# Attention by halves of the tokens, with the first half's later layers beside the second half

## The diff under test

Attention goes in eight steps: four pairs of heads for tiles 0 and 1, then the four pairs for tiles 2 and 3. A step has 4 `row_max`, a transpose of 2 tiles of maxima, and `score_b` with two 256-column matmuls on the queries in place of one of 512; an exponential still takes 1024 elements. The first half's weighted values, tail and layer norm are placed between the steps of the second half. The first FFN layer goes by halves: the first half's stands right behind the scores, the second half's behind expert tile 1. The second half's tail is placed between the matmuls of expert tiles 0 and 1. Logits and routing are done twice, for two tiles each; the first half's routing uses tanh in place of exp. The 18 matmuls on zeros of the tail are gone. The copy of the maxima into the queries moves from VectorE to ScalarE, a rounding copy of the biases too; adding `bo` moves to GpSimd, the copy of `sel` becomes a transfer, the key rows of ones are loaded, and some of the key-stacking transfers are issued by GpSimd. `experts_by_part` is what `first_tile` was, now used for tiles 0 and 2. The core of the diff:

```diff
-EXP_ORDER = [[(0, 0), (0, 1), (1, 0), (1, 1)]] * (PAIRS - 1) + [[(0, 0), (1, 0), (0, 1), (1, 1)]]
...
+STEPS = 2 * PAIRS
+UNITS = 4 * STEPS
 A_LEAD = 3
 STACK_DMAS = 3
-def build(nc, x, adj, early, late, rows, bd, b2, chunks, out):
+POOL_HEADS = (4, 5, 6)
+PV_BANK = {(0, 0): 7, (0, 1): 7, (1, 0): 6, (1, 1): 7}
+OT_BANK = {(0, 0): 7, (0, 1): 7, (1, 0): 6, (1, 1): 7}
+AT_BANKS = [7, 6]
+OP_BANKS = [7, 7]
+XT2_BANKS = [7, 6]
+H0_BANKS = [[0, 1, 2, 3], [6, 7, 3, 2]]
+LG_BANKS = [3, 4]
+LG_BACK = [2, 4]
+TILE_BANK = [4, 0, 2, 0]
...
-        def a_step(p, i):
-            return divmod(i, 2) if p == 0 else (i % T, i // T)
+        def a_unit(n):
+            k, i = divmod(n, 4)
+            hf, p = divmod(k, PAIRS)
+            if k == 0:
+                return hf, p, i // 2, i % 2
+            return hf, p, 2 * hf + i % 2, i // 2
         def half_cols(i):
...
+            def exponentials(g):
+                hf, h = divmod(g, H)
+                act.wait_ge(S["sb_mm"], g + 1)
+                if hf:
+                    act.wait_ge(S["pv1"], h // 4 + 1)
+                b = 2 + 2 * (g % 2)
+                nc.scalar.activation(big[:, 2 * h:2 * h + 2, :], ps[:, b:b + 2, :], ACT.Exp, scale=DH ** -0.5)\
+                    .then_inc(S["exp1"], 1)
+            def outputs_copy(hf, gg):
...
+            exponentials(1)
+            max_into_queries(1)
+            values_copy(1)
+            exponentials(2)
+            max_into_queries(2)
+            exponentials(3)
+            mask_copy(1)
+            for k in range(2, STEPS):
+                if k == 5:
+                    outputs_copy(0, 1)
+                if k == 6:
+                    attended_copy(0)
+                exponentials(2 * k)
+                if k + 1 < STEPS:
+                    max_into_queries(k + 1)
+                if k == 3:
+                    outputs_copy(0, 0)
+                if k == 4:
+                    act.wait_ge(S["ld_bd"], 16)
+                    nc.scalar.copy(bd_st[0:2 * BLOCK, :], bd_sb).then_inc(S["bd_hi"], 1)
+                if k == 7:
+                    rows_high(0)
+                exponentials(2 * k + 1)
             act.wait_ge(S["warmed"], 1)
             nc.scalar.activation(warm[:, :], warm[:, :], ACT.Gelu).then_inc(S["warmed"], 1)
-            act.wait_ge(S["pv1"], 4)
-            act.wait_ge(S["o_tr"], 1)
-            for i in range(2):
-                nc.scalar.copy(o_sb[:, half_cols(i)], ps[:, 7, half_cols(i)]).then_inc(S["o_copied"], 1)
...
+            hidden_first(0, 0)
+            outputs_copy(1, 0)
+            hidden_first(0, 1)
+            hidden_first(0, 2)
+            outputs_copy(1, 1)
+            hidden_first(0, 3)
+            logits_copy(0)
+            high_part(13)
+            high_part(14)
+            attended_copy(1)
+            logits_function(0)
+            for c in range(15, 19):
+                high_part(c)
+            rows_high(1)
             for c in range(KT):
-                act.wait_ge(S["h0_mm"], c + 1)
...
+            for n in range(4, UNITS):
+                row_max(n)
+                if n % 4 == 3:
+                    negate_max(n // 4)
+                if n == 27:
+                    normalise(0, 0)
+                if n == 28:
+                    normalise(0, 1)
+            first_rows(0)
+            first_rows_normed(0)
             nc.vector.tensor_scalar(lone[:, :], mx[:, :, 0], LEAST_MAX, None, ALU.is_lt).then_inc(S["lone_made"], 1)
-            for half in range(2):
-                normalise(1, half, half)
...
+            def first_routing(hf):
+                tiles, some = range(2 * hf, 2 * hf + 2), tiles_of(hf)
+                dve.wait_ge(S["lg0_tr"], hf + 1)
+                lg = ps[:, LG_BACK[hf], 0:4 * E].rearrange("p (t e) -> p t e", t=2)
+                logits_top(lg[:, :, 0:E], r_("bg0"), lg[:, :, E:2 * E], tiles)
+                nc.vector.tensor_tensor(prob[:, some, :], logit[:, some, :], top[:, some, 0:1].to_broadcast([P, 2, E]),
+                                        ALU.subtract).then_inc(S["lg0_shift"], 1)
+                top_numbers(tiles)
+                dve.wait_ge(S["lg0_act"], hf + 1)
+                if hf == 0:
+                    then(nc.vector.tensor_scalar(logit[:, some, :], prob[:, some, :], -1.0, 1.0, ALU.mult, ALU.add))
+                    then(nc.vector.reciprocal(logit[:, some, :], logit[:, some, :]))
+                    then(nc.vector.scalar_tensor_tensor(out=prob[:, some, :], in0=prob[:, some, :], scalar=1.0,
+                                                        in1=logit[:, some, :], op0=ALU.add, op1=ALU.mult))
+                then(nc.vector.tensor_reduce(psum_[:, some], prob[:, some, :], AX, ALU.add))
+                one_hot(oh, 0, some)
+                then(nc.vector.reciprocal(prec[:, some], psum_[:, some]))
+                last = nc.vector.tensor_tensor(gate[:, some, 0:E], oh[:, some, :], prec[:, some].unsqueeze(2)
+                                               .to_broadcast([P, 2, E]), ALU.mult)
+                last.then_inc(S["gate0"], 1)
+                dve.wait_ge(S["gate0"], hf + 1)
             def combine(t, half):
                 dve.wait_ge(S["gm2"], 2 * t + half + 1)
                 for e in range(half * EH, (half + 1) * EH):
                     ins = nc.vector.scalar_tensor_tensor(
...
+            first_routing(0)
+            first_rows(1)
+            combine(0, 0)
+            first_rows_normed(1)
+            combine(0, 1)
+            first_rows_low(1)
+            rows_centred(0)
+            hidden_low(1, 0)
+            combine(1, 0)
+            rows_normed(0)
+            hidden_low(1, 1)
+            hidden_low(1, 2)
+            hidden_low(1, 3)
+            combine(1, 1)
+            rows_centred(1)
+            bound(0)
+            first_routing(1)
+            combine(2, 0)
+            rows_normed(1)
+            combine(2, 1)
+            rows_centred(2)
+            bound(1)
+            combine(3, 0)
+            rows_normed(2)
+            bound(2)
+            combine(3, 1)
+            rows_centred(3)
...
+                    if p == 0:
+                        pe.wait_ge(S["mt_made"], hf + 1)
+                if k == 0:
+                    if i == 0:
+                        pe.wait_ge(S["pr_lo"], PROJ_NO["q"] + 1)
+                        pe.wait_ge(S["v_made"], 1)
+                    if i == 2:
+                        pe.wait_ge(S["pr_lo"], PROJ_NO["q0b"] + 1)
+                elif c == 0:
                     pe.wait_ge(S["exp1"], g - 1)
-                b = 2 + 2 * (g % 2) + n % 2
-                mm(ps[:, b, :], identb[:, :], maskT[:, n, :], stop=False)
-                last = mm(ps[:, b, :], k_st[:, h, tok(n)], q_st[:, p, :], start=False)
-                if n % 2:
+                b = 2 + 2 * (g % 2) + c
+                mm(ps[:, b, :], identb[:, :], maskT[:, 2 * c:2 * c + 2, half_cols(hf)], stop=False)
+                for r in range(2):
+                    last = mm(ps[:, b, half_cols(r)], k_st[:, h, tok(2 * c + r)], q_st[:, p, half_cols(hf)], start=False)
...
-                    if n < PAIRS * 2 * T:
-                        score_a(n // (2 * T), n % (2 * T))
-                    score_b(p, i)
-                    if (p, i) in ((2, 0), (2, 2)):
-                        weighted_values(0, i // 2)
-                    if (p, i) == (2, 6):
-                        outputs_back(0)
-            for half in range(2):
-                weighted_values(1, half)
-            keep_warm(3, 6)
-            for i in range(2):
-                pe.wait_ge(S["o_copied"], i + 2)
-                for t in (2 * i, 2 * i + 1):
-                    last = nc.tensor.transpose(ps[:, i, tok(t)], o_sb[:, tok(t)], ident)
-                last.then_inc(S["o_tr"], 1)
-            keep_warm(3, 6)
...
-                pe.wait_ge(S["at_copied"], i + 1)
-                for t in (2 * i, 2 * i + 1):
-                    last = mm(ps[:, 4 + i, (t % 2) * P:(t % 2 + 1) * P], xT[:, tok(t)], l_("wo"))
...
+            woven = {(1, 3): [(mask_back, (1,))],
+                     (2, 3): [(weighted_values, (0, 0, 0))], (3, 0): [(weighted_values, (0, 0, 1))],
+                     (3, 1): [(weighted_values, (0, 0, 2))], (3, 2): [(weighted_values, (0, 0, 3))],
+                     (4, 2): [(weighted_values, (0, 1, 0)), (weighted_values, (0, 1, 1))],
+                     (4, 3): [(weighted_values, (0, 1, 2)), (weighted_values, (0, 1, 3))],
+                     (5, 1): [(outputs_back, (0,))], (6, 0): [(attended_back, (0,))],
+                     (6, 2): [(project_out, (0,))], (7, 2): [(rows_back, (0,))]}
+            for k in range(1, STEPS):
+                for i in range(4):
+                    if i == 3 and k + 1 < STEPS:
+                        negmax_rows(k + 1)
+                    n = 4 * (k + 1) + i + A_LEAD
+                    if n < UNITS:
+                        score_a(n)
+                    score_b(k, i)
+                    for step, args in woven.get((k, i), ()):
```

(85 more changed lines are left out.)

712 lines of the change are left out of this document (366 added, 346 removed).

## What the kernel has to compute

```
def gnn0(x_n, h_neigh, adj, Wq, bq, Wk, bk, Wv, bv, Wo, bo, E):      # 8 heads of 16
    msg = h_neigh[None] + E[adj]
    q = (x_n @ Wq.T + bq);  k = (msg @ Wk.T + bk);  v = (msg @ Wv.T + bv)
    scores = where(adj == 0, -1e9, einsum(q, k) / sqrt(16))
    attn = where(adj == 0, 0, softmax(scores))                       # over 512 neighbours
    return einsum(attn, v) @ Wo.T + bo
def ffn0(x_n, W1, b1, Wg, bg, Wd, bd):                               # top 1 of 8 experts
    H = gelu(x_n @ W1 + b1)                                          # 512 x 512
    probs = softmax(H @ Wg + bg);  assign = argmax(probs)
    return sum over e of where(assign == e, probs[:, e] * (H @ Wd[e] + bd[e]), 0)
x = x + gnn0(layernorm(x), ...)
x = x + ffn0(layernorm(x), ...)
x = x + cosine_attention(layernorm(x), adj, Wq1, Wk1)                # layer 1
x = x + top2_of_8_experts(layernorm(x), ...)
```

## Baseline

| | before |
|---|---|
| median of 3 runs | 167.48 us (167.4 to 168.79) |
| profiled execution | 168.07 us |
| its span in the trace | 166.3 us |
| TensorE matmul busy | 154.4 us (93%), 760 instructions |
| VectorE busy | 121.5 us (73%), 320 |
| ScalarE busy | 89.2 us (54%), 163 |
| GpSimd busy | 77.1 us (46%), 84 |
| granted TensorE clock | full in all 40 slices |
| stages in the trace | scores and exponentials 12 to 55 us, tail 55 to 62.6, first FFN layer to 65.2, logits and experts to 97, second layer from there |

### One profiled run, no edit

How to read it: one execution, slowest core, us unless ns; L and a number is a source line. 1 busy time by engine, 2 the same in 40 slices (tenths; PEclk the granted TensorE clock), 3 DMA queues, 4 the chain that set the end, 5 groups by cost and what they waited for, 6 DMA issues and landing times.

```text
span 166.3 us, 2344 instructions
## 1 busy us (share of the span) xinstructions
PE 154.4 (93%) x760; PEld 103.7 (62%) x764; DVE 121.5 (73%) x320; ACT 89.2 (54%) x163; POOL 77.1 (46%) x84
## 2 busy tenths in 40 slices
PE   7988779899989989999799988989999999999992
PEld 2434445453532539858587747848878788888781
DVE  4658998994499484509999661373899699998962
ACT  3362518882578305938021446715894986876800
POOL 8999980389999551486933232030000033113330
PEclk9999999999999999999999999999999999999999
DMA  5984324996005850000000000000000000000002
GB/s 175 338 280 112 73 63 87 334 332 244 0 0 152 288 198 0 4 0 0 0 2 0 0 0 0 4 0 0 0 4 0 0 0 2 0 6 0 0 0 63
DMA packets 6700, 11.48 MB, mean 69 GB/s; under 512 B 1048, under 2 KB 2080, under 8 KB 6688
## 3 DMA queue, kind: packets, MB, share of 16 engines
q1 hardware_dynamic: 6048, 10.97, 20.5%
q10 hardware_dynamic: 640, 0.36, 0.8%
HBM read 9.89 MB, written 0.26 MB: 61 GB/s over the span
## 4 chain that ended last, share of the span: by engine, by line
PE 70%; DVE 17%; issue 4%; ACT 3%; POOL 3%; POOLq 1%; DVEq 0%
PE ps L1003 65%; DVE ps L719 6%; POOL root L364 1%; DVE q_st L735 1%; PE ps L1062 1%; DVE x L853 1%; POOL o_sb L389 1%; ACT big L622 1%; POOLq L99 1%; DVE mx L719 1%; DVE oh L830 1%; DVE gate L844 1%; DVE negm L728 1%; ACT big L500 1%; DVE stats L670 1%
## 5 line engine op out<-in xcount | busy, mean ns | idle before, releaser
L389 POOL TENSOR_TENSOR o_sb<-o_sb,part 128x512 f32<-128x512 f32 x6 | 8.3, 1388 | 41.0 <-DVE part L962 41.0
L622 ACT ACTIVATE big<-ps,early_sb 128x512 f32<-128x512 f32 x32 | 20.8, 683 | 8.5 <-PE ps L1003 8.4
L719 DVE CUSTOM_DVE_ANT_0 ps<-ps,mask 128x512 f32<-128x512 f32 x32 | 22.0, 702 | 4.1 <-PE ps L1003 4.0
L500 ACT ACTIVATE big<-ps 128x1024 f32<-128x1024 f32 x16 | 16.2, 1026 | 11.3 <-PE ps L1003 11.1
L1003 PE MATMUL ps<-q_st,k_st 128*128 128x512 f32 x32 | 17.8, 581 | 0.0
L1003 PE MATMUL ps<-k_st,q_st 96*128 96x512 f32 x32 | 13.9, 449 | 2.4 <-DVE mx L719 2.4
L376 POOL TENSOR_TENSOR w_lo<-w_raw,w_hi 128x512 fp32r<-128x512 f32 x12 | 15.3, 1277 | 1.0
L364 POOL TENSOR_TENSOR root<-base,minus_half 128x2 f32<-128x2 f32 (+2 forms) x9 | 6.3, 697 | 19.0 <-DVE base L681 19.0
L1003 PE MATMUL ps<-idle 128*128 128x512 bf16 x47 | 14.0, 434 | 1.0 <-DVE idle L691 1.0
L1003 PE MATMUL ps<-maskT,identb 128*128 128x512 bf16 (+2 forms) x35 | 13.0, 370 | 1.1 <-DVE q_st L735 0.5
L925 DVE TENSOR_TENSOR w_hi<-big,w_hi 128x512 fp32r<-128x512 f32 x16 | 13.4, 871 | 0.5 <-ACT w_hi L630 0.3
(11 more groups left out here) (244 smaller groups left out, 379.9 us busy)
## 6 DMA issues: line engine op xcount, KB each, us to landing
w_raw<-in_chunks SPq DMA_DIRECT2D x12, 256.0 KB, 5.7
adj_sb<-in_adj SPq DMA_DIRECT2D x4, 256.0 KB, 4.5
big<-in_chunks SPq DMA_DIRECT2D x4, 256.0 KB, 4.3
late_sb<-in_late SPq DMA_DIRECT2D x1, 980.0 KB, 5.0
k_raw<-in_chunks SPq DMA_DIRECT2D x3, 256.0 KB, 4.0
adj_sb<-in_chunks SPq DMA_DIRECT2D x2, 256.0 KB, 6.3
q_raw<-in_chunks SPq DMA_DIRECT2D x2, 256.0 KB, 4.2
early_sb<-in_early SPq DMA_DIRECT2D x1, 387.0 KB, 3.3
```

Source lines behind the costliest of these rows:

```text
L389: nc.gpsimd.tensor_tensor(acc[:, :], acc[:, :], part[:, e % 2, :], ALU.add).then_inc(S["acc_made"], 1)
L500: nc.scalar.activation(big[:, 4 * (h % 4) + 2 * half:4 * (h % 4) + 2 * half + 2, :], ps[:, b:b + 2, :], ACT.Exp, scale=DH ** -0.5).then_in ...
L622: nc.scalar.activation(whole[:, c, :], ps[:, (c + 1) % 4, :], ACT.Gelu, bias=e_("fb1", i, E * KT)).then_inc(S["h_act"], 1)
L719: nc.vector.tensor_tensor_reduce(out=ps[:, n % 2, :], in0=ps[:, n % 2, :], in1=mask[:, t, :], scale=1.0, scalar=-3e38, op0=ALU.add, op1=AL ...
```

## Expected

TensorE was taken to bound the kernel from 30.5 to 55 us, VectorE's row maxima before, VectorE leading late in the expert stage. 6 us forward, about 5 given back, 1 us gained: 166.3 us, range 161.5 to 170.5.

## Measured

New time over old: 1.0757, so slower.

The changed kernel took 180.45 us (median of 4 executions, 180.33 to 180.55), the kernel before, timed beside it, 167.44 us (167.35 to 168.79). The ratio is 1.0757, with a 95% interval of 1.0702 to 1.0811: slower by 13 us. That lies outside the predicted range and on the other side.

A forecast was written before the change was run, and what follows sets the result against it.

The forecast's parts named there:

- The scores end about where they did: Attention front: scores come about 3 us forward, but work woven into a full TensorE leaves their end about unchanged.
- TensorE starts the experts some 6 us earlier: Start of the expert stage: with both gaps filled, TensorE begins the experts some 6 us earlier.
- Six us forward, about five given back: Whole-kernel sum: 6 us forward on TensorE, about 5 given back to the doubled routing and waits around it.
- this tail hides behind the expert tiles: Expert stage: the second half's attention tail hides behind expert tiles 0 and 1.
- the doubled routing: Expert stage: routing is paid twice; with the waits around it, it gives back about 5 us.
- 1 us gained: Whole kernel: the net gain forecast from 6 us forward and about 5 us given back.
- The second routing starts near 86 us: Expert stage: the second half's routing starts only after tile 2, near 86 us.
- the last centred rows come at 97 to 99 us: End of the expert stage: last centred rows at 97 to 99 us, against 98.28 us before.
- 4 us of routing and 9 us of combines: Behind the second routing's start: 4 us of routing, four combines of 1.5 us with statistics between, 9 us together.
- TensorE to idle about 3 us before the second half's FFN layer: Expert stage: first routing ahead of the second half's residual and norm delays its FFN layer, TensorE idling about 3 us.
- the strongest way to a slower time: Expert stage: second half's norm queues behind routing and combine on VectorE, second routing 3 us later, kernel 170.5 us.

## Looking back

### Why the prediction was wrong

**The cause of the 13 us.** The change put new waits into TensorE's stream, the two largest 6.1 and 3.9 us, and in each the clock fell to half and stayed there for some microseconds behind it (granted clock 0.50 from 17 to 23 us and from 102 to 108 us, where the kernel before has full clock throughout). They come from orders of issue: small transfers behind large ones, the normed keys of a tile behind another tile's work on VectorE and on GpSimd, and small VectorE steps under GpSimd's long operations. That these orders are the main cause shows in the kernel that keeps the halves and rearranges them (the transfers, the orders on VectorE, ScalarE and GpSimd, GpSimd's long operations, five matmuls on zeros in the first wait; "the mended kernel" below): it took 169.88 us, a ratio of 1.0133 instead of 1.0757. The smaller part is work: without the matmuls on zeros TensorE was busy 146.0 us instead of 140.4.

**The scores end about where they did, and TensorE starts the experts some 6 us earlier.** This step failed first. The last matmul of the scores started at 57.30 us instead of 50.20, and the experts' first tile at 63.57 us instead of 65.31, 1.7 us earlier. I had taken a step of four row maxima to follow the one before it at once. But with half as many maxima per step, the second pair's keys are needed sooner than their transfers land: the first maximum of the second step came at 20.51 us, after 4.67 us of idle VectorE. With the 384 KB copy of ones moved behind the keys' low parts and two weight chunks issued later, it came at 17.06 us, and the ratio fell to 1.0535 (1.0411 to 1.0659). With the value bias added by GpSimd in four pieces, so that no negation of maxima took 2.04 us, and the expert stage's orders changed too, the first tile began at 58.91 us, 6.4 us ahead. So the size was right for a front without these waits, and the sum had no term for them.

**Six us forward, about five given back.** Even in the mended kernel this sum does not come out, since the 6 us are in part work put off and not time gained. The fair partner of the mended kernel is the undivided one with GpSimd's last six weight splits moved into the second layer's attention, where the mended kernel has its last seven. It took 166.26 us against 169.88, both timed on one chip. In their traces the halves' first expert tile begins 5.4 us earlier (58.86 for 64.27) and their last features come 3.4 us later (99.53 for 96.13), so the stage between is 8.8 us longer, 40.7 us against 31.9. TensorE is busy for 35.9 us of the one and 31.4 of the other: 4.5 of the 8.8 us are matmuls, above all the second half's tail and first FFN layer, which the halves run behind the start of the experts. The other 4.3 us are idle. I had said that this tail hides behind the expert tiles, but in the kernel before TensorE was busy for 32.0 of the 33.4 us of that stage, and the sum charges nothing for it. How much of the idle time belongs to the doubled routing, to which I gave the 5 us, no run shows; the longest waits there were for normed keys (1.6 and 1.3 us) and for the second half's Gelu (1.2 us). So even mended the halves are 3.6 us slower than their partner, where I forecast 1 us gained.

**The second routing starts near 86 us, and the last centred rows come at 97 to 99 us.** They came at 93.4 and 110.3 us. The later start is largely made of the first tile's delay (4.7 us against the mended kernel) and of the place of the second logits behind the start of the last tile (2.3 us, measured by turning them earlier). Behind it I had counted 4 us of routing and 9 us of combines. The routing took 4.1 us, though three of its steps were stretched, and the rest 13.0 us, of which VectorE stood idle for 4.4 us: its step for the lengths of tile 2's keys stood in front of the last combine and waited, through ScalarE, for TensorE, which had itself stood 6.1 us before tile 1's normed keys. So what failed here is an overlap: I counted VectorE's work and no wait of VectorE for TensorE. Moving VectorE's steps for the keys left TensorE's wait at 6.1 us, turning the logits earlier left it at 5.9 us; GpSimd's power for tile 2 stood in front of its factor for tile 1. With both orders changed the wait fell to 1.8 us, and the ratio to 1.0644 (1.0584 to 1.0703), a smaller gain than the wait, as 1.9 us returned before the last features. I had read VectorE's rows alone, and no order of GpSimd's.

**What came true.** I expected TensorE to idle about 3 us before the second half's FFN layer; its waits there were 0.8 and 1.9 us. In the mended kernel the second routing started at 85.9 us and the last centred rows came at 97.3 us, as forecast. That is in part luck, since that kernel has GpSimd's operations in other places than the one that I forecast.

**What I named as the strongest way to a slower time** was the second routing 3 us later still because the second half's norm queues behind routing and combine. It is at most a small part. Doing that norm ahead of the first routing brought tile 2 forward by 1 us and the kernel nothing (1.0377 against 1.0382), but it delayed that routing by 6 us. Doing it between routing and combine, with the turn and FFN layer behind it woven into tile 1, brought the second routing 3.2 us forward and the ratio to 1.0217 (1.0131 to 1.0302) from 1.0301 (1.0189 to 1.0414), which overlap.

**What stays open.** The cost of the half clock alone: 16 matmuls on zeros in the first wait kept the clock full there and brought the first tile forward by 1.2 us, but the time stayed (1.0754), with a new dip at 80 to 90 us. Which of the two edits to the transfers counted was not tried, nor each edit of the mended kernel alone, so their shares can't be added up; the order on VectorE alone and the earlier logits alone had no measurable effect.

### What to carry to other kernels

Before work is woven into another stage, write down for each crossing value which engines it passes and what stands in front of it in each of their streams and in the DMA queues; the trace names only the last one, and here the wait stayed when VectorE's order alone was changed and went when GpSimd's was changed with it. Work that is said to hide behind another stage hides only where its engine is idle there: TensorE was busy 32.0 of 33.4 us in the stage that was to take a tail and half an FFN layer. A finer division brings the first use of every operand forward, so small transfers that were hidden come to the front and must be issued ahead of the large ones. Put GpSimd's long elementwise work where VectorE has slack, not beside chains of small steps; moved beside a layer norm it cost more than beside the routing.

### What the runs showed of the hardware

**Small VectorE steps under GpSimd's elementwise work.** A step of 0.17 to 0.19 us took 0.7 to 1.2 us while GpSimd subtracted 128x512 blocks (1.3 us each), and 2.04 us while it added one of 128x1024 (2.36 us). Moving that GpSimd work away, with nothing else changed, returned the two long steps of the undivided kernel's routing from 1.17 and 1.13 to 0.19 us each, and the kernel took 166.26 us for 167.59 (0.9923, 0.9891 to 0.9955). Moved beside the last layer norm instead, it lost more than it gave (1.0117). The Trainium skill, "GPSIMD Engine Reference", section 1 "Specifications", says that GpSimd shares its SBUF interfaces with VectorE, with contention for VectorE instructions in a 2-port mode or with two SBUF inputs. The trace agrees that they contend; of the stretched steps some have two SBUF inputs (0.91 us) and some one, as the cast (0.93 us), and no run here shows which mode those were in.

**Small transfers beside large ones.** Transfers of low parts between SBUF buffers landed 2.0 us (median) after issue in the kernel before. Here 32 KB took 5.1 us from SyncE's queue and 4.7 us from GpSimd's, and 64 KB took 4.6 us from ScalarE's, with a 384 KB transfer and 256 KB chunks in flight. So another issuing engine was no way round. With the 384 KB behind them and two chunks issued later they took 3.0, 3.5 and 3.0 us. Not all were late: the 64 KB low parts that SyncE issued at 18.69 us and later took 2.1 us. The Trainium skill, "DMA: Bandwidth & Descriptors", section "Issuing engines are not separate DMA queues", says that transfers from all these engines run on the same 16 DMA engines and interleave; the three numbers of the changed kernel (5.1, 4.7 and 4.6 us) agree.

**The clock.** TensorE stood for 3.9 us from 15.8 to 19.7 us; its granted clock was 0.50 (1.2 GHz) in each microsecond from 17 to 23 and full (2.4 GHz) from 24 us. In the wait of 6.1 us, from 97.3 to 103.4 us, it fell again and was 0.50 from 102 to 108 us. A 128x512 matmul in bf16 took 0.65 us at 22.03 and 0.39 us at 23.24 us. Matmuls on zeros kept it full in the front and bought no time. In the mended kernel (halves kept, orders rearranged, 169.88 us) it was 0.999 over the span, with no zeros added to the expert stage.
